# Attention scores of four head groups on 32 rows of TensorE each, from one copy of the queries

### What is the reference?

```python
B, T, C = 2, 128, 128; H, D = 16, 8            # ctx: (2, 2048, 128)
# A (causal: only the first 128 context rows count) and B
scores = einsum('bhtd,bhsd->bhts', q, k) / sqrt(D) + causal
out    = einsum('bhts,bhsd->bhtd', softmax(scores), v) @ Wo.T
# D (the kernel visits the context tiles that the mask keeps)
scores = where(keep, einsum('bhnd,bhmd->bhnm', q * SCALE, k), -inf)
# x = x + A(ln(x)); x + B(ln(x)); x + moe(ln(x)); x + D(ln(x)); x + scan(ln(x)); x + ffn(ln(x))
```

### What was edited?

QZ is gone. ScalarE writes one plain copy of the queries (QT) in A and D with the bias added in A; in B VectorE's rotary step already leaves QT, and ScalarE writes nothing. The scale of the scores moves into `delta`, with which the keys are spread. A group's product takes the 32 partitions of QT and of the keys that belong to the group, at the matching 32 rows of TensorE. In A and B batch 0's four masks are issued ahead of its four products; in D the two masks of a group go ahead of its two products.

```diff
-CONST, ... delta=J, slot=SLOTS, tile=1, batch=B, expert=E, group=G)
+CONST, ... delta=J, slot=SLOTS, tile=1, batch=B, expert=E)
...
-            def queries(p, b, source, bias=None):
-                for g in range(G):
-                    last = e.activation(QZ[:, b, g, :], source, ACT.Identity, scale=group[:, g:g + 1],
-                                        bias=0.0 if bias is None else bias[:, g:g + 1])
-                last.then_inc(sem(p + "qt"), 1)
+            def queries(p, b, source, bias=0.0):
+                e.activation(QT[:, b, :], source, ACT.Identity, bias=bias).then_inc(sem(p + "qt"), 1)
...
-            queries_B(0)
-            queries_B(1)
             softmax("B_", 1)
...
-            e.tensor_scalar(bqs[:, :], group, part(first, FIRST, "bq"), None, ALU.mult).then_inc(sem("bqs"), 1)
...
-                        last.then_inc(sem("B_qr"), 1)
+                        last.then_inc(sem("B_qt"), 1)
...
+            def of_group(out, g, q, k):
+                rows_ = slice(32 * g, 32 * g + 32)
+                return e.matmul(out, q[rows_, :], k[rows_, :], start=False, stop=True, tile_position=(32 * g, 0),
+                                skip_group_check=True)
...
                     for s in range(ns):
                         k = g if ns == 1 else 2 * (g % 2) + s
                         bias(S[:, k, :].rearrange("p (j k) -> p j k", j=J), b * ns + s)
-                        last = mm(S[:, k, :], QZ[:, b, g, :], kb[:, b * ns + s, :, :].rearrange("p j k -> p (j k)"),
-                                  start=False)
+                    for s in range(ns):
+                        k = g if ns == 1 else 2 * (g % 2) + s
+                        last = of_group(S[:, k, :], g, QT[:, b, :],
+                                        kb[:, b * ns + s, :, :].rearrange("p j k -> p (j k)"))
                     last.then_inc(sem(p + "scores"), 1)
+
+                def first_scores():
+                    e.wait_ge(sem(p + "kb"), 1)
+                    e.wait_ge(sem(p + "qt"), 1)
+                    for g in range(G):
+                        bias(S[:, g, :].rearrange("p (j k) -> p j k", j=J), 0)
+                    for g in range(G):
+                        of_group(S[:, g, :], g, QT[:, 0, :], kb[:, 0, :, :].rearrange("p j k -> p (j k)"))\
+                            .then_inc(sem(p + "scores"), 1)
...
-                for i in range(ahead):
-                    scores(i)
+                if ns == 1:
+                    first_scores()
+                else:
+                    for i in range(ahead):
+                        scores(i)
...
-    put("delta", (r[:, None] // DH % J == np.arange(J)[None, :]))
-    put("group", SCALE * (r[:, None] // 32 == np.arange(G)[None, :]))
+    put("delta", SCALE * (r[:, None] // DH % J == np.arange(J)[None, :]))
```

More of the change, by code:

```diff
@@ L42 @@
 FIRST, FIRST_W = columns(wq=P, wk=P, wv=P, bq=1, bk=1, ctx=B * P)
-CONST, CONST_W = columns(ident=P, causal=P, before=P, cos=P, sin=P, delta=J, slot=SLOTS, tile=1, batch=B, expert=E, group=G)
+CONST, CONST_W = columns(ident=P, causal=P, before=P, cos=P, sin=P, delta=J, slot=SLOTS, tile=1, batch=B, expert=E)
 CONSTB, CONSTB_W = columns(ident=P, causal=P, before=P)
@@ L93, in program @@
         delta = part(const, CONST, "delta")
-        group = part(const, CONST, "group")
         ones = sb("ones", [P, P])
@@ L107, in program @@
         xnT = sb("xnT", [P, B * P])
-        QZ = sb("QZ", [P, B, G, P])
         KT = sb("KT", [P, P])
         QT = sb("QT", [P, B, P])
-        bqs = sb("bqs", [P, G])
         rope = sb("rope", [P, 2, 2, P])
@@ L395, in _ @@
                 xn_transposed(0, b)
-            e.wait_ge(sem("bqs"), 1)
+            e.wait_ge(sem("first_in"), 16)
             for b in range(B):
                 e.wait_ge(sem("A_q"), b + 1)
-                queries("A_", b, T[:, b, P:2 * P], bqs)
+                queries("A_", b, T[:, b, P:2 * P], part(first, FIRST, "bq"))
             softmax("A_", 1)
@@ L405, in _ @@
                              ACT.Copy).then_inc(sem("B_va"), 1)
-            def queries_B(b):
-                e.wait_ge(sem("B_qr"), b + 1)
-                queries("B_", b, QT[:, b, :])
-            queries_B(0)
-            queries_B(1)
             softmax("B_", 1)
@@ L1168, in general @@
                                gbias[:, :].unsqueeze(1).to_broadcast([P, J, P]), stop=False)
-                            last = mm(S[:, g, :], QZ[:, b, g, :],
-                                      gKB[:, :, :].rearrange("p j k -> p (j k)"), start=False)
+                            last = of_group(S[:, g, :], g, QT[:, b, :], gKB[:, :, :].rearrange("p j k -> p (j k)"))
                         last.then_inc(sem(f"g_scores{b}"), 1)
```

### What does the profiler show before the change?

How to read it: one execution, slowest core, us unless ns; L and a number is a source line. 1 busy time by engine, 2 the same in 40 slices (tenths; PEclk the granted TensorE clock), 3 DMA queues, 4 the chain that set the end, 5 groups by cost and what they waited for, 6 DMA issues and landing times.

```text
span 167.3 us, 2756 instructions
## 1 busy us (share of the span) xinstructions
PE 134.7 (81%) x965; PEld 83.4 (50%) x965; DVE 105.8 (63%) x266; ACT 74.4 (44%) x292; POOL 57.6 (34%) x70
## 2 busy tenths in 40 slices
PE   6969698986799898699885859999949779995413
PEld 2634444664264656599843325454436537672112
DVE  0679985357997363997260797878761044477692
ACT  3065999215699651224105168676663004100301
POOL 8800756210275419999111033333370010001000
PEclk9999999999999998589999999999987999999555
DMA  4999970000000000000000000000000000000001
GB/s 170 347 419 412 423 261 2 0 0 0 0 4 0 2 4 0 0 0 4 4 0 0 0 4 0 0 4 0 0 0 4 6 2 0 0 0 0 4 0 31
DMA packets 3227, 8.81 MB, mean 53 GB/s; under 512 B 357, under 2 KB 1545, under 8 KB 2954
## 3 DMA queue, kind: packets, MB, share of 16 engines
q1 hardware_dynamic: 3066, 8.25, 12.8%
q10 hardware_dynamic: 144, 0.35, 0.6%
HBM read 8.47 MB, written 0.13 MB: 51 GB/s over the span
## 4 chain that ended last, share of the span: by engine, by line
PE 52%; DVE 26%; POOL 7%; ACT 5%; issue 4%; DMA 2%; POOLq 0%; SPq 0%; DVEq 0%
PE S L929 29%; PE T L978 8%; POOL PR L304 6%; DVE PR L536 6%; PE T L929 5%; DVE MX L532 4%; DMA first<-in_first 2%; PE O L995 2%; DVE MX L530 2%; PE D L995 2%; PE D L929 2%; PE O L929 1%; ACT QZ L352 1%; DVE xn L518 1%; ACT xnT L386 1%
## 5 line engine op out<-in xcount | busy, mean ns | idle before, releaser
L304 POOL TENSOR_TENSOR PR<-PR,RSUM 128x512 f32<-128x512 f32 x24 | 29.0, 1209 | 49.9 <-DVE RSUM L551 49.9
L362 ACT ACTIVATE PR<-PR 128x128 f32<-128x128 f32 (+1 forms) x96 | 31.8, 336 | 11.3 <-DVE PR L536 11.2
L978 PE MATMUL T<-const,PR 128*128 128x128 f32 x128 | 20.1, 293 | 8.4 <-POOL PR L304 8.4
L978 PEld LDWEIGHTS T<-const,PR 128*128 128x128 f32 x128 | 14.8, 147 | 18.8 <-POOL PR L304 16.7
L371 ACT ACTIVATE PT<-T 128x512 f32<-128x512 f32 x32 | 18.2, 591 | 10.4 <-PE T L978 10.4
L536 DVE TENSOR_TENSOR PR<-S,MX 128x512 f32<-128x512 f32 (+1 forms) x24 | 20.9, 869 | 0.8
L929 PE MATMUL S<-onesb 128*128 128x512 bf16 x70 | 18.3, 406 | 1.3 <-POOL onesb L282 1.3
L362 ACT ACTIVATION_READ_ACCUMULATOR PR<-PR 128x1 f32 x96 | 18.3, 191 | 0.0
L929 PE MATMUL S<-KBx,QZ 128*128 128x512 f32 x32 | 16.3, 592 | 0.0
L929 PE MATMUL S<-KB,QZ 128*128 128x512 f32 x32 | 16.3, 592 | 0.0
L532 DVE TENSOR_REDUCE MX<-S 128x4 f32<-128x1024 f32 x8 | 9.8, 1222 | 8.5 <-PE S L929 8.5
(11 more groups left out here) (235 smaller groups left out, 225.7 us busy)
## 6 DMA issues: line engine op xcount, KB each, us to landing
w<-in_w SPq DMA_DIRECT2D x4, 512.0 KB, 7.7
w<-in_w SPq DMA_DIRECT2D x2, 1024.0 KB, 11.4
scanw<-in_scanw SPq DMA_DIRECT2D x1, 906.0 KB, 14.0
ffn<-in_ffn SPq DMA_DIRECT2D x1, 768.0 KB, 15.4
selfw<-in_selfw SPq DMA_DIRECT2D x1, 576.0 KB, 5.3
cross<-in_cross SPq DMA_DIRECT2D x1, 448.0 KB, 6.4
const<-in_const ACTq DMA_DIRECT2D x1, 345.5 KB, 3.3
first<-in_first SPq DMA_DIRECT2D x1, 321.0 KB, 4.0
```

The source lines that it names most:

```text
L304: e.tensor_tensor(t, t, RSUM[:, i, :].unsqueeze(2).to_broadcast([P, J, P]), ALU.mult)\
L362: last = e.activation(t, t, ACT.Exp, accum_out=SUM[:, i, j:j + 1])
L978: last = e.transpose(T[:, u % 2, j * P:(j + 1) * P], PR[:, i % 4, s * J + j, :], ident)
```

### How fast was the old version?

| | before |
|---|---|
| time, median of 3 runs | 169.61 us (169.49 to 174.69) |
| profiled execution: span | 167.3 us |
| TensorE busy | 134.7 us (81%) |
| VectorE busy | 105.8 us (63%) |
| ScalarE busy | 74.4 us (44%) |
| GpSimd busy | 57.6 us (34%) |
| chain of waits | PE 52%, DVE 26%, POOL 7%, ACT 5%, issue 4%, DMA 2% |
| granted TensorE clock, 46 to 62 us | 1.00 |
| granted TensorE clock, 91 to 127 us | 0.96 |

### Did it help?

Change in run time: +15.0%.

The changed kernel takes 194.81 us (median of 4 runs, 194.58 to 194.96) against 169.59 us before: a ratio of 1.150, 95% interval 1.147 to 1.154. The forecast of almost no change, 169.2 us, missed by 25.6 us. Some executions of one kernel are several per cent longer than its others, at a lower mean clock; a ratio and its interval compare the quick ones.

The account below looks back on a forecast made before the run. It took the attentions to be bound by alternating TensorE, vector engines and GpSimd, and the middle of A and B by TensorE; 169.6 - 1.6 (query spreading) + 1.2 (tiling switches) = 169.2 us, range 167.4 to 171.8 us.

Parts of the forecast that it names:

- the change takes none of that away there: the 512 columns still stream twice: Middle of A and B: a group's mask and two product passes, 1.07 us on TensorE, get no shorter.
- TensorE sets the pace in the middle of A and B: Middle of A and B: TensorE bounds each group, its mask and two product passes taking 1.07 us between transposes and values.
- batch 0's four products can overlap: Only these four products can overlap; no gain was counted, as VectorE eats results more slowly than TensorE makes them.
- The gain of 1.6 us: ScalarE's spreading of the queries leaves the path: about 0.9 us in B, 0.7 us in D, nothing in A.
- The tiling switch: TensorE's change of tiling between mask and product: 0.1 us for each of 12 score pieces in A, B and D, +1.2 us.
- strongest way to slower: Each tiling switch costs 0.2 us, into 12 pieces and out of some 11: +4.6 us against -1.6 us, 172.6 us.

### Why was the prediction wrong?

**The main cause.** The granted TensorE clock fell from full to half in A, B and D, and in A and B it stayed there nearly to the end of their groups, because the score products had moved from all 128 rows to row tiles. The mean clock of the profiled execution went from 0.932 to 0.792 and the time from 169.59 to 194.81 us. With every score product put back over all 128 rows, and all else as changed, the kernel took 167.96 us (166.07 to 168.15), in the profiled execution at full clock throughout A, B and D.

**The step that failed: "the change takes none of that away there: the 512 columns still stream twice".** The forecast priced a product by its columns and took TensorE's clock as given, 1.00 as in the kernel before. The columns are as many as before; the clock at which they stream isn't. In A a group takes 4.05 us instead of 2.01 us, although TensorE is busy 17.21 of 17.50 us there. The copies of the queries that the change removes were mostly zeros, but products over all 128 rows, zeros included, kept the clock at full. That TensorE sets the pace in the middle of A and B was right, and is why its clock cost so much.

**Busy is not enough.** With the pause behind the first products filled by 18 dummy products over 128 rows, A and B kept full clock; with the same 18 on 32 rows, TensorE was busy without a gap and the clock fell at about 16.3 us anyway. The first took 170.17 to 181.16 us, the second 193.82 to 196.21 us. The Trainium skill, "TensorE: Matmul & The Clock Gate", Part 1, What's actually happening, says that the clock gate follows how busy TensorE has been recently. By that rule alone the filled pause on 32 rows would have kept full clock; the trace differs, and it decides: what kind of product keeps TensorE busy matters as well.

**The pause was missed as well, and the loss takes both.** The forecast said that batch 0's four products can overlap and that nothing comes of it, since VectorE is slower. They did overlap: eight passes in 1.11 us, against some 3.4 us. B's first maximum came no sooner for it, 5.82 us after the first activations of B are written (50.45 - 44.63), against 5.60 us with all products over 128 rows. But TensorE then idles for over 4 us in A and in B, and that by itself drops the clock. With only those four products on 32 rows and all later ones over 128, the clock fell at 17.4 us and was back at 24.3 us, and the whole kernel took 170.77 us (interval of the ratio 0.998 to 1.013). With the later ones on 32 rows and the pause filled by products over 128 rows, A and B kept full clock and took 49.74 instead of 66.42 us. So in A and B the row tiles cost twice: their overlap opens the pause in which the clock falls, and behind it the mix with 32-row products doesn't raise it again. A shorter pause is enough for that: with only the first four over 128 rows and the later ones on 32, TensorE idled 2.4 us, the clock fell at 20.5 us, and the kernel took 187.36 us (179.39 to 190.05). The Trainium skill, "TensorE: Matmul & The Clock Gate", Why this matters for your kernels, gives 3.07 times for four products of 32 rows and 512 columns on distinct row groups. In A the four take 1.14 us by the timeline, and 3.60 us over all 128 rows, 3.2 times, so the trace is near it.

**The gain of 1.6 us was right.** The forecast put it down to ScalarE's four copies of the queries, which leave the path in B and D. With all products over 128 rows, B's first maximum came 5.60 us after the first activations of B are written, instead of 6.52 us: 0.92 us, forecast 0.9. In D it came 3.00 us after the same mark instead of 3.85 us: 0.85 us, forecast 0.7. The time was 1.5 us below the 169.50 us of the kernel before (ratio 0.980 to 0.996).

**The tiling switch was priced at half of what it costs.** The forecast took 0.1 us for each of 12 score pieces, between mask and product. At full clock a group in A takes 2.21 instead of 2.01 us, and a group's scores in D 2.46 us (0.54 + 1.92) instead of 2.27 us. That is 0.2 us, some 0.1 us ahead of the product and as much again behind it, which its sum left out: on 12 pieces 2.4 us and not 1.2. With the clock held up the change would thus have come out at 169.6 - 1.6 + 2.4 = 170.4 us, an estimate. The two quickest of the runs with the pause filled over all rows, 170.2 and 172.5 us, lie near it.

**The forecast's strongest way to slower was the wrong mechanism as well.** Its 172.6 us had switches of 0.2 us on the way in and 0.2 us on the way out, twice what they cost, and no clock.

**What stays open.** The experts' block, which the change doesn't touch, lost 6.1 us of the 25.8 us: its clock fell in the routing steps before it, where it fell in the kernel before as well, but came back only after 17 us instead of after 7. With each score product on 64 rows it came back early there and D was low instead, at the same total. What decides it was not tried. The experts' 64 products go over all 128 rows, with 64 columns each, and in the changed kernel they kept TensorE busy without a gap (15.50 of 15.50 us) at a clock of 0.50; so being over all rows doesn't suffice either, and row tiles are not the only work that leaves the clock down. Nor is it settled what the mix does in D: in the changed kernel the clock fell at 119.7 us and was back at 126.4 us, while in the slowest run with the pause filled over all rows it stayed low for 30 us of the same work. It was not tried either whether it is row tiling or the number of rows in use that doesn't count: on 64 rows the kernel took 194.59 us, no better than on 32.

### What carries over to other kernels?

Where TensorE sets the pace at full clock, a product over all 128 rows that multiplies mostly zeros may be worth keeping: cut to a row tile it streams no fewer columns, and it may give up half the clock. Before products are moved to row tiles, look at how much of the stretch's work they are, and in the granted clock whether the work left around them holds it and raises it again; the engine's busy share doesn't tell. And where overlapped products run into a slower consumer, the time that they save turns into a pause on TensorE, so look at what stands in it. Here the pause filled with products over all rows brought the kernel back to 1.010 times the time before (0.997 to 1.023), with 0.2 us per group still to pay for the tiling.

### What did the runs show of the hardware?

- A stretch without a gap of products on 32 rows lets the granted clock fall from 2.4 to 1.2 GHz (1.00 to 0.50 at about 16.3 us, in work that began at 12.4 us), just as a pause does (1.00 to 0.50 at 17.2 us, idle from 14.0 us).
- The mix of 32-row products with transposes, masks and values keeps the clock where it is: at 1.00 through A and B when it entered high, at 0.50 for 18 us when it entered low. In D, where the products make up more of the mix, it fell from 1.00 with TensorE busy 4.77 of 4.90 us, and came back within the stage in one run and not for 30 us in another.
- Products over all rows, masks and transposes raised it from 0.50 to 1.00 after 5.4 us in A. The experts' small products, over all rows but of 64 columns each, left it at 0.50 for 15.5 us without a gap.
- Products on 64 rows did no better than on 32 (194.59 and 194.81 us), while eight passes on two row tiles took 1.99 us and on four 1.14 us, the last pass's modelled end included.
- Going from masks over all rows to a product on a row tile and on to transposes or values costs 0.2 us per group more than with a product over all rows, at full clock.
